# Second expert layer of a four-layer network: bias rows asked for later under a semaphore of their own, gate weights formed ahead of the second root, dense products that nobody reads

### Which function is being tuned?

```python
aff = x @ centroids.T                      # x: 4096 tokens x 256, layer-normalised
assign = jnp.argmax(aff, axis=1)           # one expert of 8 per token
order = jnp.argsort(assign); xs = x[order]; es = assign[order]
alpha = sigmoid(aff[order] at es)
for e in range(8):
    h = _layernorm(xs, ln_g[e], ln_b[e])
    h = relu(h @ w1[e].T + b1[e])          # 256 -> 1024
    ye = xs + h @ w2[e].T + b2[e]          # 1024 -> 256
    y = y + where(es == e, ye, 0)
out = alpha * y + (1 - alpha) * xs         # put back in the first order, added to x
```

### What does the change do?

The request for `b2` waits for the fourth gather (`x_in[3]`) instead of the side write, and has the semaphore `b2_in`, on which VectorE waits ahead of the first result. `alpha + 1` on GpSimd and its reciprocal on VectorE move ahead of the second root's refinement and of the one-hot rows. TensorE gets products of the identity with the constants, into a bank that is overwritten later: 6 after the rank products, 2 after `hot_e`, a short one ahead of each later chunk of the index products, 6 after these.

```diff
-        w_in = sem("f_w_in")
+        w_in, b2_in = sem("f_w_in"), sem("f_b2_in")
-        REFINED, VARIED, SCALED, REFINED2, ALL_PARTS = 3, 6, 7, 16, 19
+        REFINED, VARIED, SCALED, WEIGHED, REFINED2, ALL_PARTS = 3, 6, 7, 14, 17, 19
...
-            sp.wait_ge(q["side_out"], 16)
-            sp.dma_start(b2[...], a["L1_ffn_b2"]...partition_broadcast(P)).then_inc(w_in, 16)
+            sp.wait_ge(x_in[3], 16)
+            sp.dma_start(b2[...], a["L1_ffn_b2"]...partition_broadcast(P)).then_inc(b2_in, 16)
...
             step(pool.tensor_copy(nm1, nmr[:, :]))
+            pool.wait_ge(q["exp2"], 1)
+            step(pool.tensor_scalar(alpha, alpha, 1.0, None, ALU.add))
             refined(3)
             pool.wait_ge(q["recip"], 4)
             step(pool.tensor_tensor(rs2, rstd[:, :], t0, ALU.mult))
             step(pool.tensor_tensor(nm2, shift, t0, ALU.mult))
-            pool.wait_ge(q["exp2"], 1)
-            step(pool.tensor_scalar(alpha, alpha, 1.0, None, ALU.add))
...
-            act.wait_ge(w_in, 16 * 3)
+            act.wait_ge(w_in, 16 * 2)
...
             pe.matmul(tot_ps[:, 0:NT * NE], cst[:, C_ONE:C_ONE + P], oh, start=True, stop=True).then_inc(q["rank"], 1)
+            def keep_busy(n, cols=512):
+                for _ in range(n):
+                    pe.matmul(bank[0][:, 0:cols], ident, cst[:, 0:cols], start=True, stop=True)
+            keep_busy(6)
+            pe.wait_ge(q["hot_e"], 1)
+            keep_busy(2)
             pe.wait_ge(q["hot_p"], 1)
             for t in range(NT):
                 if t % CHUNK == 0:
+                    if t:
+                        keep_busy(1, 256)
                     pe.wait_ge(q["hot_l"], t // CHUNK + 1)
...
             ins.then_inc(q["used"], 1)
+            keep_busy(6)
             pe.wait_ge(q["slot"], 2)
...
             dve.reciprocal(t0, tt).then_inc(q["recip"], 1)
+            dve.wait_ge(q["part"], WEIGHED)
+            dve.reciprocal(side[:, :, 4], alpha).then_inc(q["side"], 1)
...
             low_bits(1)
-            dve.wait_ge(q["part"], ALL_PARTS)
-            dve.reciprocal(side[:, :, 4], alpha).then_inc(q["side"], 1)
             low_bits(2)
...
-            dve.wait_ge(w_in, 16 * 3)
+            dve.wait_ge(w_in, 16 * 2)
...
                 rectified(n, e)
+                if n == 1:
+                    dve.wait_ge(b2_in, 16)
                 if n:
                     results(n - 1, before)
```

More of the change, by code:

```diff
@@ L1956, in _ @@
                 sp.dma_start(dst, a[name]).then_inc(w_in, 16)
-            sp.wait_ge(q["side_out"], 16)
-            sp.dma_start(b2[:, :, :].rearrange("p e n -> p (e n)"), a["L1_ffn_b2"].rearrange("e n -> (e n)").partition_broadcast(P)).then_inc(w_in, 16)
+            sp.wait_ge(x_in[3], 16)
+            sp.dma_start(b2[:, :, :].rearrange("p e n -> p (e n)"), a["L1_ffn_b2"].rearrange("e n -> (e n)").partition_broadcast(P)).then_inc(b2_in, 16)
         @block.gpsimd
```

### What does the profiler show before the change?

How to read it: one execution, slowest core, us unless ns; L and a number is a source line. 1 busy time by engine, 2 the same in 40 slices (tenths; PEclk the granted TensorE clock), 3 DMA queues, 4 the chain that set the end, 5 groups by cost and what they waited for, 6 DMA issues and landing times. The chain is left out here.

```text
span 1027.7 us, 16995 instructions
## 1 busy us (share of the span) xinstructions
PE 845.1 (82%) x4786; PEld 684.8 (67%) x4786; DVE 641.7 (62%) x1834; ACT 395.0 (38%) x1071; POOL 378.4 (37%) x411
## 2 busy tenths in 40 slices
PE   0775777633789879999887999992699999999995
PEld 0544443322435559999746888882599999999995
DVE  5874888897649976886565788877343433333331
ACT  1431212113763236666433355531234343433431
POOL 7574000000113357776053453203444434343431
PEclk9997555556899999999986999996699999999998
DMA  7004132231254015556452674245311111111100
GB/s 237 13 21 104 28 63 54 50 47 36 82 201 211 1 36 160 172 177 165 116 147 73 216 253 168 63 165 227 83 35 41 38 37 42 33 43 32 43 17 21
DMA packets 62014, 96.39 MB, mean 94 GB/s; under 512 B 18703, under 2 KB 50128, under 8 KB 60458
## 3 DMA queue, kind: packets, MB, share of 16 engines
q1 hardware_dynamic: 37831, 61.61, 18.4%
q0 software_dynamic: 10688, 29.27, 10.1%
q10 hardware_dynamic: 13408, 4.47, 1.9%
HBM read 63.82 MB, written 28.66 MB: 90 GB/s over the span
## 5 line engine op out<-in xcount | busy, mean ns | idle before, releaser
L2125 PEld LDWEIGHTS f_bank<-f_xT,ctx_sb 128*128 128x128 f32 x1248 | 148.1, 195 | 4.1 <-issue 2.1
L2125 PE MATMUL f_bank<-f_xT,ctx_sb 128*128 128x128 f32 x1248 | 148.6, 278 | 1.6 <-ACT f_xT L2061 1.6
L2140 PE MATMUL f_bank<-l_w,ctx_sb 128*128 x624 | 141.0, 379 | 0.0
L2140 PEld LDWEIGHTS f_bank<-l_w,ctx_sb 128*128 128x128 f32 x624 | 115.6, 190 | 14.1
L2228 DVE TENSOR_TENSOR xres<-f_bank,f_b 128x256 f32<-128x256 f32 x39 | 16.6, 425 | 169.0 <-PE f_bank L2140 169.0
L1459 POOL DMA_INDIRECT rows<-ys,slot x64 | 64.6, 1009 | 98.0 <-DVE xres L1682 55.6
L2015 POOL DMA_INDIRECT out<-xres,f_row_out x39 | 39.2, 1005 | 156.2 <-DVE xres L2231 156.2
L2061 ACT ACTIVATE f_xT<-f_bank,f_lgb 128x128 f32<-128x128 f32 x78 | 31.4, 453 | 166.1 <-PE f_bank L2113 166.1
L1128 PEld LDWEIGHTS e_bank<-l_w 128*128 128x128 f32 x640 | 76.4, 196 | 1.0
L1128 PE MATMUL e_bank<-l_w 128*128 128x128 f32 x640 | 76.4, 279 | 0.0
L883 POOL DMA_INDIRECT rows<-xn,e_gidx x56 | 59.5, 1063 | 21.2 <-issue 14.9
(11 more groups left out here) (369 smaller groups left out, 1802.3 us busy)
## 6 DMA issues: line engine op xcount, KB each, us to landing
l_w<-in_l_w SPq DMA_DIRECT2D x13, 1024.0 KB, 10.2
ys<-e_arena SPq DMA_DIRECT2D x20, 512.0 KB, 3.5
xres<-in_x SPq DMA_DIRECT2D x4, 1024.0 KB, 9.5
e_w<-in_w SPq DMA_DIRECT2D x1, 4096.0 KB, 13.7
xr<-xres SPq DMA_DIRECT2D x8, 512.0 KB, 4.0
xn<-rows SPq DMA_DIRECT2D x6, 512.0 KB, 2.9
l_w<-in_l_w SPq DMA_DIRECT2D x1, 3072.0 KB, 9.6
e_w<-in_w SPq DMA_DIRECT2D x1, 2048.0 KB, 17.5
```

The lines of the kernel that those rows point to most:

```text
L2125: ins = pe.matmul(bank[4 * u + f // 4][:, (f % 4) * P:(f % 4 + 1) * P], w1_now[:, kb, f * P:(f + 1) * P], xT[u][:, kb, :], start=(kb == 0) ...
L2140: ins = pe.matmul(bank[4 * u + RES][:, 0:D], hT[u][:, f, :], flat2(flat2b(w2[:, f:f + 1, bass.ds(e, 1), :])), start=(f == 0), stop=(f == F ...
```

### How long did it take before?

| what | us |
|---|---|
| time, median of 3 (lowest, highest) | 1029.45 (1029.21, 1030.77) |
| profiled execution: its time, its span | 1029.47, 1027.7 |
| PE, DVE, ACT, POOL busy over the span | 845.1, 641.7, 395.0, 378.4 |
| from 749 us to 1000 us of the span, PE busy | all of it, at clock 1.00 |
| the gate stage and the first tile, 700 us to 740 us | PE busy 13.4 of 40, clock 0.50 to 0.60 |

### What was expected?

TensorE has no gap from the third tile, so the first tile's earlier start and end carry through. Gate 1.3, clock 2.95 and transposes 0.3 sum to 4.55 us, giving 1024.9 us, range 1023.7 to 1027.3.

### What happened to the run time?

Run time stayed within half a per cent, down by 0.44%.

The changed kernel takes 1023.77 us, median of 8 runs (1021.84 to 1028.16), against 1030.03 us for the kernel before, median of 8 runs (1025.78 to 1031.47). The estimated ratio is 0.9956, which is 4.5 us less, with a 95% interval of 0.9935 to 0.9977, so 2.4 to 6.7 us less; the two medians alone lie 6.26 us apart. The profiled execution took 1021.84 us, with a span of 1020.1 us.

A forecast was written before the change was run, and what follows sets the result against it.

The forecast's parts named there:

- From the third tile on TensorE has no gap, so what is won ahead of it is kept.: TensorE from the third tile on: what the first tile's products start and end earlier is carried unchanged to the end.
- The row indices bind next: Gate stage: write of side 1.5 to 2 us sooner, but indices ready only at 722.30, so gather some 0.8 us sooner.
- Without the bias rows beside it the gather lands 0.5 us sooner.: First gather in the gate stage: without the 1 MB of bias rows beside it, it lands perhaps 0.5 us faster.
- ScalarE's wait for the bias rows is nearly all hidden behind the rows' arrival.: Gate stage: ScalarE's wait for the bias rows is nearly all hidden behind the rows' arrival; no separate size given.
- The clock is worth 2.95 us in the first tile and 0.3 in its transposes.: TensorE at tile 0: clock up, saving 2.95 us in the w1 products and 0.3 us in the transposes.
- The first six dense products bring the clock up and the last six then start at full clock.: TensorE before tile 0: first six begin near 705, last some 8 us; last six fill about 721.3 to 726.5.
- The sum, 4.55 us, and 1024.9 us.: Whole kernel: 1.3 us gate, 2.95 us clock and 0.3 us transposes give 4.55 us less, so 1024.9 us.
- the gather's term: Gather's duration in the gate stage: perhaps 0.5 us faster without the 1 MB of bias rows beside it.
- The strongest way to a slower time: Half clock through the gate: last six take 10.2 us, hold transposes until 731.5, tile 0 slow: 1032 us; slower 0.03.

### Why was the prediction right, and which of its terms was off?

The main cause: the dense products (the products that nobody reads) hold TensorE at full clock for the first tile. Its w1 products took 6.52 us before and 3.87 us after. The stage from the first step of the gate stage to the third tile's w1 products, behind which TensorE has no gap, got 4.82 us shorter. With the dense products alone added to the kernel before, that stage got 2.74 us shorter; taken out of the changed kernel, it got 2.22 us longer. The rest, 2.1 to 2.6 us, comes from the rows being ready for VectorE 2.24 us earlier: without any dense product the changed kernel's stage was still 2.60 us shorter than before. Asking for the bias rows early again cost 1.10 us; forming the gate weights late again cost 1.15 us, some 0.4 of it by way of the clock.

| kernel | third tile's w1 starts, us after the gate stage's first step | first tile's w1, us |
|---|---|---|
| before | 42.42 | 6.52 |
| before, dense products added | 39.68 | 3.87 |
| change, no dense products | 39.82 | 5.83 |
| change, all dense products but the last six | 39.80 | 5.84 |
| change, only the last six | 39.35 | 3.87 |
| change, gate weights late | 38.75 | 3.87 |
| change, bias rows early | 38.70 | 3.87 |
| change | 37.60 | 3.87 |

Point by point:

- *From the third tile on TensorE has no gap, so what is won ahead of it is kept.* Right: 282.3 us follow the start of the third tile's w1 products before and after.
- *The row indices bind next, so the gather starts 0.8 us sooner although the write leaves 1.5 to 2 us sooner.* The mechanism is right: the gather's releaser in the trace changed from the write of side to the indices, and it started 0.66 us sooner. The write left only 0.97 us sooner, and even of that the indices, which came no sooner (19.30 us after the stage's first step before, 19.43 after), left 0.66. What the reorder could save is small because the addition of 32 columns on GpSimd is stretched wherever it stands beside VectorE's one-hot work: 1.14 us at the end of the chain, 1.37 us in its new place. The Trainium skill ("SBUF — State Buffer", section "SBUF: two separate sides") describes the port pair that VectorE and GpSimd share as an exclusive lock held for a whole instruction, which VectorE also takes with two inputs from SBUF. By that rule one GpSimd step is held until the VectorE operation ends, and the trace agrees: the addition started at 709.13 us and ended at 710.50, VectorE's one-hot operation ran from 708.90 to 710.36.
- *Without the bias rows beside it the gather lands 0.5 us sooner.* **This term was mis-sized.** From the gather's start to VectorE's first use it took 4.48 us before and 2.90 after: 1.58 us. With the bias rows asked for early again, and nothing waiting for them, it was 4.23 us; so the 1 MB transfer beside the gather is the cause of 1.33 us of it; the other 0.25 us stays open. The Trainium skill ("DMA: Bandwidth & Descriptors", section "Issuing engines are not separate DMA queues") says that transfers asked for by different engines run interleaved on the same 16 DMA engines. The trace agrees, with 1.33 us as the price of one such neighbour here.
- *ScalarE's wait for the bias rows is nearly all hidden behind the rows' arrival.* Right for the kernel before: ScalarE took up the first transposes 0.20 us behind their end there (729.56 to 729.76 us) and 0.20 us behind it after (724.61 to 724.81), though its copy of the weights waited for the bias rows only before. With the dense products alone added to the kernel before, the transposes were quicker and the wait showed, as 0.17 us. Nor were the bias rows missed when they were asked for later, at 728.09 us: VectorE's first result began at 738.06 and had waited for TensorE.
- *The clock is worth 2.95 us in the first tile and 0.3 in its transposes.* Right in kind, a little too large: 2.65 us, since the first two tiles take 3.87 us at full clock and only the later ones 3.57; the trace of the kernel before had the 3.87 us, at its second tile (737.87 us). The transposes gave 0.25 (0.66 us to 0.41 us).
- *The first six dense products bring the clock up and the last six then start at full clock.* The outcome is as forecast, the way isn't. The first six brought the clock up, and took 6.61 us and not some 8, since it rose while they ran. But the clock, up since 704 to 705 us, fell again at 715, after TensorE had stood idle from 708.7 to 710.4 and from 712.4 to 714.8, and came back at 718 to 719 during the index products. The last six began at 718.70 and took 5.40 us. I had allowed for no second fall. It was close: with the gate weights late again the last six began before the clock was back, took 7.01 us and held up the transposes, which cost some 0.4 of that kernel's 1.15 us. In both kernels that form the gate weights late the clock came back 21.6 us after the stage's first step, in the changed one and the one with the bias rows early after 18.2.
- *The sum, 4.55 us, and 1024.9 us.* The stage gained 4.82 us, and the measured median is 1023.77, at the very edge of the range, whose low end was 1023.7. That the sum came out near is in part luck: the gather's term was 1.1 us too small, and three others made up for part of it, being too large by 0.1 to 0.3 us each: the gather's start, the first tile's products, and VectorE's first operation on the rows, for which I had allowed no change (0.74 us instead of 0.41, beside GpSimd's copy of the weights). The medians differ by 6.26 us, more than the stage gives, but the estimated ratio says 4.5 us, and its interval, 2.4 to 6.7 us, holds the stage's 4.82. The start of the stage moves from run to run, by 5.2 us in eight profiles of identical code ahead of it, which is room enough for the rest; that it is the rest isn't shown.
- *The strongest way to a slower time: dense products at half clock that stand in the way of the transposes, and a first tile still slow.* Its first half exists. With the last six dense products alone kept, they took 7.71 us and the transposes started at 25.75 us instead of 23.98. But the same products brought the clock up, so the first tile still took 3.87 us, and that kernel's stage was 3.07 us shorter than before.

On the clock, the Trainium skill ("TensorE: Matmul & The Clock Gate", Part 1) says that it has two levels, 1.2 and 2.4 GHz, and that what decides is how busy TensorE has lately been. The trace agrees with both: stretches read 0.50 or 1.00 (values between are stretches in which it changes), and products that nobody reads raise it too: behind the first of them it rose at 704 to 705 us in the changed kernel, and in the kernel before, without them, it stayed at 0.50 from 702 us to 736.

Open: what makes the clock fall at 715 us was not tried by itself, and each kernel has one profile, so a difference of a few tenths between two of them is not settled. The first tile at half clock came out as 6.52 us before and as 5.83 and 5.84 us in two kernels whose rows were earlier; whether the 0.7 us goes with the kernel or with the execution is not known. That the clock also moves by itself is shown: with all dense products but the last six, and the same code for TensorE up to there, it rose and fell 1.2 us later than in the changed kernel.

### What carries over to other kernels?

If TensorE stands idle ahead of a stage that it bounds, look at the granted clock at the stage's start; products that nobody reads are worth most when they reach up to the real work and are over when its input is there (2.22 us here). A full clock that was won early and lost again 8 us before the work was worth nothing (the third tile at 39.80 us against 39.82 with no such products), and products started at half clock ran 7.71 us and stood in the way, which left 0.47 us. Keep a large transfer that nobody needs yet off the DMA engines while a small one on the critical path is under way, and when a chain is shortened, first look which of the parallel chains ends next: it caps the gain.

### What did the runs show of the hardware that was not expected?

- The clock can fall with work in between: it was at 1.00 at 714 us and at 0.50 from 715 on, though TensorE had been idle for no more than 2.4 us at a time (712.4 to 714.8), with 1.98 us of products ahead of that and 1.7 us of idle time ahead of those. Without any work the fall came at different distances in two executions of the same code: 3.5 us behind the last product in the kernel before (698.40 to 701.9) and 2.3 us in the changed one (695.62 to 697.9), ahead of the gate stage in both.
- The time to the rise varies: 5.7 us from the first transposes (727.26) to 733 us in one kernel and 7 us (728.90 to 736) in another, with nearly the same work. From the start of the rank products, with dense ones following at once, it took 4.6 us in four kernels (700.26 to 704.8 in the changed one) and 5.8 in a fifth with the same code up to there (705.42 to 711.2).
- A gather of one tile of rows was slowed from 2.89 to 4.21 us by a 1 MB transfer asked for 1.1 us ahead of it.
